# Preln attention kernel: the high parts of u and of the MLP weights move from ScalarE to GpSimd

## The chip, the cores and the metric

One core of one Trainium2 chip runs the whole program. The metric is device time in microseconds (us), and a kernel's time is the median of its runs. TensorE (PE) does the matrix products, VectorE (DVE) and ScalarE (ACT) the elementwise work, GpSimd (POOL) elementwise work too, and SyncE's queue (SP) issues the transfers.

## The reference, cut to what matters

The layer takes x of 1024 tokens by 256 columns. A first block mixes tokens by normalised Fourier products with a running sum; the second is an attention of 16 heads and a gated MLP:

```python
x = x + attn_ref(layernorm(x), W_q, W_kv, W_o)
h = rmsnorm(layernorm(x), ln1_w)
attn = softmax(causal(q @ k.T / 4)) @ v @ Wo.T
mod = 0.1 * tanh(attn @ A)
h = rmsnorm(layernorm(x), ln2_w)
gate = silu(h @ W_in.T + mod * (h @ A) @ B)
out = x + ... + (gate * (h @ W_up.T)) @ W_down.T
```

## The kernel before, in words

The program has three stages. Up to about 80 us it makes the normalised input u (kept turned as `u_t`), q, k and the values, and stacks q and k in three bf16 parts each in `q_stack` and `k_stack`. Then comes attention, up to about 200 us. Then the MLP, with fp32r products that take each operand as a high part and a low part.

Attention runs over eight units (`UNITS`), each one group of four heads by one chunk of 512 queries. A unit has 4 or 8 steps (a block of 128 keys each), and a step is two pairs, so the 48 steps have 96 pairs. For a pair TensorE makes two score products into one of two PSUM buffers `pair` (L767, and on the diagonal a mask product, L773), ScalarE takes the exponents (L1074), and TensorE weighs the values with the two pairs of a step (L793, eight instructions, into `pv`). TensorE starts the scores of pair m only when the exponents of pair m-2 are out of the same buffer. Between the pairs TensorE makes the scores of a later unit once more (L752, into three banks `bank`), of which VectorE takes row maxima (L1278); at the end of a unit VectorE splits the maxima into three bf16 parts, TensorE turns them (L744), ScalarE reads them into `mrows` (L1082) and a DMA puts them into `q_stack`. At the end of a unit ScalarE also copies `pv` out (L944, `read_pv`).

The order of all this is one list, `ORDER`, which a planner in the file computes from fixed costs. Every engine walks through the same list. The planner does not know of the high halves, so the list is the same before and after.

The MLP's operands are split in eight halves (`halves`, number p): 0 and 1 are `u_t` into `u_hi` and `u_lo`, 2 and 3 `w_down`, 4 and 5 `w_up`, 6 and 7 `w_in`; the last four are scaled by `lnw` on the way. A high half is a rounding copy of 128 x 1024 values (`high_half`, L1089, on ScalarE), the low half is what is left (`low_half`, L1323 and L1327, on VectorE). The high halves are written over parts of `q_stack` and `k_stack`, so each may only be made after the last pair that reads those parts: `FREE_AFTER` names the unit. VectorE makes low halves 0, 1 and 4 to 7 right after its last maximum, and 2 and 3 in the MLP. TensorE waits for the six of them before the MLP's first product (L883); it also needs all exponents first.

`split_turns` put the ScalarE copies at chosen pairs m of the list (`HIGH_TURNS`): halves 0 and 1 ahead of the exponents of pairs 44 and 47, 2 and 3 ahead of 60 and 63, 4 to 7 ahead of 68, 71, 74 and 77.

GpSimd's stream ends, in the kernel before, with the split of the small matrix B (L1170 to L1174), at 94.6 us.

Of the kernel before, what the change touches and what calls it, by code (L numbers as in the profile page):

```python
# [34 lines left out]
ALU = mybir.AluOpType  # L35
ACT = mybir.ActivationFunctionType
# [61 lines left out]
UNIT_STEPS = [max(n for n, (unit, _, _) in enumerate(STEPS) if unit == un) + 1 for un in range(len(UNITS))]  # L98
# [8 lines left out]
def last_of_unit(n):  # L107

    return n + 1 in UNIT_STEPS
# [24 lines left out]
RING_USE, PAIR, WEIGH, PROJECT, VALUES, WARM = "ring use", "pair", "weigh", "project", "values", "warm"  # L134
# [101 lines left out]
ORDER = attention_order()  # L236


SPLITS = 8


FREE_AFTER = (3, 3, 4, 4, 5, 5, 5, 5)


def split_turns():

    turns = {}
    for p, unit in enumerate(FREE_AFTER):
        m = 2 * UNIT_STEPS[unit] + 4 + 3 * (p % 2 if unit < 5 else p - 4)
        turns[ORDER.index((PAIR, m))] = p  # L250
    return turns


HIGH_TURNS = split_turns()

PROJECTIONS = [(hf, c, w) for c in range(NC) for hf in range(NI) for w in range(2)]
# [7 lines left out]
MLP_LOADS = 6  # L266
# [15 lines left out]
def seq_preln_kernel(nc, x, xt, wq, wkv, wo_t, ln, fwq_t, fwk_t, fwv, fwo, a, b, win_t, wup_t,  # L282
                     wdown_t, consts, out):
    with ExitStack() as ctx:
        def sb(name, shape, dt=F32):
            return ctx.enter_context(nc.sbuf_tensor(name, shape, dt))
# [30 lines left out]
        def placed(name, shape, base, offset=0):  # L317
# [31 lines left out]
        lnw = sb("lnw", [P, 2, NI])  # L349
# [92 lines left out]
        ld_wo, ld_mask, ld_cst, ld_attn, ld_ln, ld_mlp, ld_b, b_stacked = (  # L442
            sem(f"ld_{n}") for n in ("wo", "mask", "cst", "attn", "ln", "mlp", "b", "b_stacked"))
# [8 lines left out]
        pe_ring, pe_pair, pe_pv = sem("pe_ring"), sem("pe_pair"), sem("pe_pv")  # L452
# [20 lines left out]
        whigh_ready, wsplit_ready = sem("whigh_ready"), sem("wsplit_ready")  # L473
# [113 lines left out]
        def _(pe):  # L587
# [334 lines left out]
            for t in range(NT):  # L922
# [4 lines left out]
                for f in range(NF):  # L927
# [5 lines left out]
        halves = [(u_t, u_hi, u_lo, 0), (u_t, u_hi, u_lo, 1)] + [  # L933
                 (v[0].rearrange("p (i f) d -> p i (f d)", i=NI), v[1][:, :, :].rearrange("p (i f) d -> p i (f d)", i=NI),
                  v[2][:, :, :].rearrange("p (i f) d -> p i (f d)", i=NI), i)
                 for v in ((w_down, w_down_hi, w_down_lo),) for i in range(NI)] + [
                 (w_up, w_up_hi, w_up_lo, 0), (w_up, w_up_hi, w_up_lo, 1),
                 (w_in, w_in_hi, w_in_lo, 0), (w_in, w_in_hi, w_in_lo, 1)]
# [8 lines left out]
        def _(act):  # L947
# [58 lines left out]
            for n in range(NT + 4):  # L1006
# [20 lines left out]
                if 0 <= n - 3 < NT:  # L1027
                    act.wait_ge(var2_ready, n - 2)
                    nc.scalar.activation(stds2[:, n - 3:n - 2], mv2[:, n - 3, 1:2], ACT.Sqrt, bias=eps[:, 1:2],
                                         scale=1 + RMS_EPS).then_inc(std2_ready, 1)  # L1030
                if n == 5:
                    act.wait_ge(pe_wu, 1)
                    act.wait_ge(ld_ln, 16)
                    for i in range(NI):
                        nc.scalar.activation(w_u[:, i, 0:D], b8[7][:, i * D:(i + 1) * D], ACT.Copy,
                                             scale=lnw[:, 0, i:i + 1]).then_inc(wu_ready, 1)
                        nc.scalar.activation(w_u[:, i, D:D + R], a_sb[:, i, :], ACT.Copy,
                                             scale=lnw[:, 1, i:i + 1]).then_inc(wu_ready, 1)
# [42 lines left out]
                    act.wait_ge(max_landed[u - 2], 16)  # L1081
                nc.scalar.copy(mrows[:, u % 2, :], bank[use % RING][0:MROWS * G, :]).then_inc(mrows_ready, 1)  # L1082

            def high_half(p):
                whole, high_of, _, i = halves[p]
                if p == 2:
                    act.wait_ge(ld_mlp, 16 * MLP_LOADS)
                scale = lnw[:, 1, i:i + 1] if p >= 4 else 1.0
                nc.scalar.activation(high_of[:, i, :], whole[:, i, :], ACT.Copy, scale=scale).then_inc(whigh_ready, 1)  # L1089

            for at, (kind, n) in enumerate(ORDER):
                if at in HIGH_TURNS:
                    high_half(HIGH_TURNS[at])
                if kind == RING_USE and USES[n][1] is None:
                    read_rows(n)
                if kind == PROJECT:
                    first_part(n)
                    if n > 2 * NI:
                        second_part(n - 1)
                elif kind == VALUES:  # L1100
                    if n == EARLY_TILES:
                        second_part(2 * NI * NC - 1)
                    read_values(n)
                elif kind == PAIR:
                    weights_of_pair(n)
                    if n == 2 * NSTEP - 2:
                        tanh(0)
                elif kind == WEIGH:
                    if last_of_unit(n):
                        read_pv(act, STEPS[n][0])  # L1110
# [15 lines left out]
        @block.gpsimd  # L1126
        def _(pool):
            nc.gpsimd.memset(eps[:, 0:1], LN_EPS).then_inc(eps_set, 1)
            nc.gpsimd.memset(eps[:, 1:2], LN_EPS * RMS_EPS).then_inc(eps_set, 1)
            pool.wait_ge(eps_set, 2)  # L1130
            pool.wait_ge(centered, 2 * NI)
            nc.gpsimd.memset(k_stack[KROWS:KROWS + MROWS, :, :, :, :].rearrange("p g c j n -> p (g c j n)").bitcast(F32),
                             TWO_MINUS_ONES).then_inc(pool_set, 1)
            pool.wait_ge(pool_set, 1)
            nc.gpsimd.memset(vals[:, :, :, R:VW], 1.0).then_inc(pool_set, 1)

            def add_to_sum(t):
                pool.wait_ge(kvn_ready, t + 1)
                if t >= 2:
                    pool.wait_ge(sum_ready, t - 1)  # L1140
                before = kv_sum[:, t, :] if t >= 2 else qkn[:, 0, D:2 * D]
                nc.gpsimd.tensor_tensor(kv_sum[:, t + 1, :], before, qkn[:, t % 2, D:2 * D], ALU.add).then_inc(sum_ready, 1)

            def scale_attn(w, i):
                nc.gpsimd.tensor_scalar(w[:, i, :], w[:, i, :], lnw[:, 0, i:i + 1], None, ALU.mult)\
                    .then_inc(scaled_attn, 1)

            add_to_sum(1)
            add_to_sum(2)
            pool.wait_ge(ld_ln, 16)  # L1150
            pool.wait_ge(ld_attn, 32)
            scale_attn(f_q, 0)
            add_to_sum(3)
            scale_attn(f_q, 1)
            add_to_sum(4)
            scale_attn(f_k, 0)
            add_to_sum(5)
            scale_attn(f_k, 1)
            add_to_sum(6)
            for n in range(2 * NI * NC):  # L1160
                hf, c, w = PROJECTIONS[n]
                cols = slice(c * BANK, (c + 1) * BANK)
                pool.wait_ge(rest1, n + 1)
                pool.wait_ge(part2, n + 1)
                nc.gpsimd.tensor_tensor(part[w][hf][:, 2, cols], rest[:, n % 2, :], part[w][hf][:, 1, cols],
                                        ALU.subtract).then_inc(part3, 1)

            steps = Counted(pool_steps)
            pool.wait_ge(ld_b, 16)
            pool.wait_ge(pool_steps, steps.mark(nc.gpsimd.tensor_copy(b_parts[:, 0, :], b_sb)))  # L1170
            pool.wait_ge(pool_steps, steps.mark(
                nc.gpsimd.tensor_tensor(b_rest, b_sb, b_parts[:, 0, :], ALU.subtract)))
            pool.wait_ge(pool_steps, steps.mark(nc.gpsimd.tensor_copy(b_parts[:, 1, :], b_rest)))
            nc.gpsimd.tensor_tensor(b_parts[:, 2, :], b_rest, b_parts[:, 1, :], ALU.subtract).then_inc(bparts_ready, 2)  # L1174

        @block.vector
        def _(dve):
# [273 lines left out]
```

## Time and profile before

| what | value |
|---|---|
| median of 3 runs | 279.75 us (279.37 to 280.05) |
| the profiled execution | 279.43 us, of which the span is 277.5 us |
| TensorE busy | 260.7 us, 94% |
| VectorE busy | 189.0 us, 68% |
| ScalarE busy | 148.2 us, 53% |
| GpSimd busy | 32.6 us, 12% |
| granted TensorE clock | 1.0 of full speed in all slices |

The span runs from the first to the last instruction of the program; the 1.9 us beside it lie around the program. A TensorE that is shown busy is not at its peak: its instructions overlap and their ends are modelled, so whether it lost time is read from the starts of its instructions.

### The profile page before, as it was taken

How to read it: one execution, taken by the hardware profiler on the slowest of the kernel's cores; microseconds unless marked ns; L12 is line 12 of the kernel's file. 1: busy time of each engine (PE TensorE's matmuls, PEld its weight loads, DVE VectorE, ACT ScalarE, POOL GpSimd, SP SyncE). 2: the span in 40 equal slices, each digit the busy share in tenths (PEclk: the TensorE clock that was granted, in tenths of full speed). 3: DMA queues.
4: the chain of work that ended last, by engine and by line, in shares of the span. 5: the costliest groups of instructions: out<-in, count | busy, mean ns of one | idle time of the engine just before them, and what ended most of it. 6: DMA issues, size and time to landing. Idle time of an engine off the chain costs nothing.

```text
span 277.5 us, 4742 instructions
## 1 busy us (share of the span) xinstructions
PE 260.7 (94%) x1615; PEld 152.6 (55%) x1615; DVE 189.0 (68%) x639; ACT 148.2 (53%) x257; POOL 32.6 (12%) x30
## 2 busy tenths in 40 slices
PE   3999979979879999999999999999999999999996
PEld 3666746634444443344424533323586777778995
DVE  3078998759959999897869999963564663445111
ACT  2234565544455638648795689997616644434000
POOL 0932421412403600000000000000000000000000
PEclk9999999999999999999999999999999999999999
DMA  6950003597969417800000000000000000000111
GB/s 162 354 186 2 1 0 113 185 328 242 296 205 255 136 28 243 266 2 12 22 3 0 2 3 2 0 4 0 1 2 0 1 0 2 0 0 14 45 41 56
DMA packets 15824, 22.32 MB, mean 80 GB/s; under 512 B 1640, under 2 KB 12872, under 8 KB 15800
## 3 DMA queue, kind: packets, MB, share of 16 engines
q1 hardware_dynamic: 15800, 22.01, 25.5%
q8 instruction: 13, 0.21, 0.3%
q14 instruction: 11, 0.09, 0.1%
HBM read 14.37 MB, written 7.34 MB: 78 GB/s over the span
## 4 chain that ended last, share of the span: by engine, by line
PE 72%; DVE 9%; ACT 7%; DMA 5%; issue 4%; SPq 1%; POOL 1%; ACTq 0%; DVEq 0%; POOLq 0%
PE pair L883 12%; PE pv L793 12%; PE bank L752 11%; PE pair L767 10%; PE bank L929 8%; DMA k_stack<-spread 3%; PE pair L644 3%; ACT region_a L1074 3%; PE pair L773 2%; PE pv L883 2%; PE pair L706 2%; PE bank L599 1%; PE pv L706 1%; PE pair L893 1%; DMA region_a<-in_wq 1%
## 5 line engine op out<-in xcount | busy, mean ns | idle before, releaser
L1278 DVE CUSTOM_DVE_ANT_0 junk<-bank,cst 128x512 bf16<-128x512 f32 (+1 forms) x192 | 95.6, 554 | 14.8 <-PE bank L752 14.1
L1074 ACT ACTIVATE region_a<-pair 128x1024 f32<-128x1024 f32 (+3 forms) x96 | 73.1, 808 | 30.4 <-PE pair L773 23.5
L752 PE MATMUL bank<-k_stack,q_stack 96*128 96x512 bf16 (+1 forms) x192 | 50.2, 330 | 3.1 <-DMA k_stack<-spread 2.8
L767 PE MATMUL pair<-q_stack,k_stack 99*128 99x512 bf16 (+3 forms) x192 | 48.5, 327 | 1.8 <-ACT region_a L1074 1.1
L793 PE MATMUL pv<-region_a,vals 128*32 128x512 f32 (+3 forms) x384 | 41.0, 498 | 0.1
L752 PEld LDWEIGHTS bank<-k_stack,q_stack 96*128 96x128 bf16 x192 | 16.4, 96 | 42.2 <-DVE mpart L1278 30.2
L767 PEld LDWEIGHTS pair<-q_stack,k_stack 99*128 99x128 bf16 x192 | 17.5, 98 | 19.5 <-ACT region_a L1074 11.0
L773 PE MATMUL pair<-later_b,ident_b 128*128 128x128 bf16 x128 | 24.9, 219 | 0.0
L929 PE MATMUL bank<-w_down_hi,hidden 128*128 128x256 f32 x128 | 22.9, 281 | 0.0
L1117 ACT ACTIVATE vals<-pair 128x512 f32<-128x512 f32 x16 | 9.5, 597 | 21.6 <-PE pair L893 21.6
L929 PEld LDWEIGHTS bank<-w_down_hi,hidden 128*128 128x128 f32 x128 | 19.6, 188 | 0.0
L929 PE MATMUL bank<-w_down_lo,hidden 128*128 128x256 f32 x64 | 17.9, 279 | 0.0
L1403 DVE TENSOR_TENSOR vals<-vals,pair 128x512 f32<-128x512 f32 x11 | 7.6, 688 | 13.0 <-ACT vals L1117 13.0
L1278 DVE DVE_READ_ACCUMULATOR2_ANT mpart<- 128x1 f32 x192 | 16.0, 83 | 0.0
L644 PE MATMUL pair<-region_a,x_t 128*128 128x512 f32 x32 | 15.0, 596 | 0.7 <-ACT region_a L951 0.7
L1412 DVE TENSOR_TENSOR region_b<-bank,base 128x256 f32<-128x256 f32 x8 | 3.4, 425 | 17.0 <-PE bank L929 17.0
L793 PEld LDWEIGHTS pv<-region_a,vals 128*32 128x32 f32 x384 | 7.7, 108 | 12.1 <-issue 8.6
L773 PEld LDWEIGHTS pair<-later_b,ident_b 128*128 128x128 bf16 x128 | 12.6, 98 | 2.6
L883 PE MATMUL pair<-u_hi,w_in_hi 128*128 128x512 f32 x32 | 12.9, 404 | 0.0
L883 PE MATMUL pair<-u_hi,w_in_lo 128*128 128x512 f32 x32 | 12.7, 397 | 0.0
L883 PE MATMUL pair<-u_lo,w_in_hi 128*128 128x512 f32 x32 | 12.5, 390 | 0.0
L929 PEld LDWEIGHTS bank<-w_down_lo,hidden 128*128 128x128 f32 x64 | 12.0, 188 | 0.0
(150 smaller groups left out, 399.3 us busy)
## 6 DMA issues: line engine op xcount, KB each, us to landing
spread<-region_c SPq DMA_DIRECT2D x8, 384.0 KB, 2.7
q_stack<-spread SPq DMA_DIRECT2D x8, 384.0 KB, 4.2
k_stack<-spread SPq DMA_DIRECT2D x8, 384.0 KB, 4.9
spread<-region_c SPq DMA_DIRECT2D x8, 256.0 KB, 2.9
x_t<-in_xt SPq DMA_DIRECT2D x2, 512.0 KB, 7.7
region_b<-in_x SPq DMA_DIRECT2D x2, 512.0 KB, 9.0
spread<-region_c SPq DMA_DIRECT2D x8, 128.0 KB, 2.5
region_c<-in_wdown_t SPq DMA_DIRECT2D x2, 512.0 KB, 8.7
```

What stands on the lines that cost most here:

```text
L644: last = nc.tensor.matmul(PSUM_QK[t % 3], x_t[:, i, t * P:(t + 1) * P], spec_w[:, i, :], start=(i == 0), stop=(i == NI - 1))
L706: product = nc.tensor.matmul(PART_BANKS[n % 4], weights[:, i, hf * P:(hf + 1) * P], u_t[:, i, c * BANK:(c + 1) * BANK], start=(i == 0), st ...
L752: nc.tensor.matmul(bank[use % RING][:, 0:keys], q_stack[0:KROWS, c, g, j, i % QT * P:(i % QT + 1) * P], k_stack[0:KROWS, g, k, j, 0:keys], ...
L767: last = nc.tensor.matmul(pair[m % 2][:, e, 0:BANK - q0], k_stack[0:KROWS + MROWS, g, b // QT, j, b % QT * P:(b % QT + 1) * P], q_stack[0: ...
L773: last = nc.tensor.matmul(pair[m % 2][:, e, 0:P], ident_b[:, :], later_b[:, :], start=False, stop=True)
L793: last = nc.tensor.matmul(pv[j * VW:(j + 1) * VW, q0:BANK], vals[:, b, g * G + j, :], probs[:, (m + j // 2) % PRING, j % 2, 0:BANK - q0], ...
L883: last = nc.tensor.matmul(out, w[:, i, cols], act[:, i, toks], start=(i == 0 and k == 0), stop=(stop and i == NI - 1 and k == len(passes) ...
L929: last = nc.tensor.matmul(b8[4 + t % 3][:, 0:D], hidden[f][:, part_h, toks], w[:, f, :], start=(f == 0 and k == 0), stop=(f == NF - 1 and ...
L1074: nc.scalar.activation(probs[:, m % PRING, :, 0:columns], pair[m % 2][:, :, 0:columns], ACT.Exp, scale=HD ** -0.5).then_inc(exp_ready, 1)
L1117: nc.scalar.activation(gate[:, n % 4, :], b8[n % 2], ACT.Silu).then_inc(silu_ready, 1)
L1278: nc.vector.tensor_tensor_reduce(junk[:, use % RING, 0:keys], bank[use % RING][:, 0:keys], cst[:, mask:mask + keys], 1.0, LOWEST, ALU.add, ...
L1403: nc.vector.tensor_tensor(gate[:, n % 4, :], gate[:, n % 4, :], UP_BANKS[n % 3], ALU.mult).then_inc(gated, 1)
```

## The change

ScalarE no longer makes the high halves: `split_turns`, `HIGH_TURNS` and `high_half` go. GpSimd makes all eight, behind the split of B, in the order p = 0 to 7. Each waits for the count of pairs of TensorE (`pe_pair`) that says that the unit of `FREE_AFTER` is through (40, 56 and 64 pairs), half 2 also for the MLP's loads. Halves 0 to 3 are a `tensor_copy`, 4 to 7 a `tensor_scalar` with a per-partition factor.

```diff
-def split_turns():
-
-    turns = {}
-    for p, unit in enumerate(FREE_AFTER):
-        m = 2 * UNIT_STEPS[unit] + 4 + 3 * (p % 2 if unit < 5 else p - 4)
-        turns[ORDER.index((PAIR, m))] = p
-    return turns
-
-HIGH_TURNS = split_turns()
...
-            def high_half(p):
-                whole, high_of, _, i = halves[p]
-                if p == 2:
-                    act.wait_ge(ld_mlp, 16 * MLP_LOADS)
-                scale = lnw[:, 1, i:i + 1] if p >= 4 else 1.0
-                nc.scalar.activation(high_of[:, i, :], whole[:, i, :], ACT.Copy, scale=scale).then_inc(whigh_ready, 1)
-
-            for at, (kind, n) in enumerate(ORDER):
-                if at in HIGH_TURNS:
-                    high_half(HIGH_TURNS[at])
+            for kind, n in ORDER:
...
+            for p in range(SPLITS):
+                whole_of, high_of, _, i = halves[p]
+                pool.wait_ge(pe_pair, 2 * UNIT_STEPS[FREE_AFTER[p]])
+                if p == 2:
+                    pool.wait_ge(ld_mlp, 16 * MLP_LOADS)
+                if p >= 4:
+                    ins = nc.gpsimd.tensor_scalar(high_of[:, i, :], whole_of[:, i, :], lnw[:, 1, i:i + 1], None, ALU.mult)
+                else:
+                    ins = nc.gpsimd.tensor_copy(high_of[:, i, :], whole_of[:, i, :])
+                ins.then_inc(whigh_ready, 1)
```

ScalarE at the start of the fifth unit, in the kernel before: `region_a<-pair` are exponents, `region_b<-pv` is the copy of the last unit's result, `mrows<-bank` the maxima.

```order
144 L944 COPY region_b<-pv 128x512
145 L1082 CAST mrows<-bank4 12x512
146 L1089 ACTIVATE u_hi_56<-u_t 128x1024
147 L1074 ACTIVATE region_a<-pair0 128x1024
148 L1074 ACTIVATE region_a<-pair1 128x1024
149 L1074 ACTIVATE region_a<-pair0 128x1024
150 L1089 ACTIVATE u_hi_56<-u_t 128x1024
151 L1074 ACTIVATE region_a<-pair1 128x1024
```

The same place after the change (the line numbers are those of the changed file).

```order
144 L931 COPY region_b<-pv 128x512
145 L1069 CAST mrows<-bank4 12x512
146 L1061 ACTIVATE region_a<-pair0 128x1024
147 L1061 ACTIVATE region_a<-pair1 128x1024
148 L1061 ACTIVATE region_a<-pair0 128x1024
149 L1061 ACTIVATE region_a<-pair1 128x1024
```

The two copies into `u_hi` are gone from between the exponents; the other six go in the same way, and the orders of TensorE and VectorE do not change.

The end of GpSimd's stream after the change; in the kernel before it stopped behind the last row of `region_d<-region_d`.

```order
22 L1148 CAST region_d<-region_d 16x1024 [waits ld_b]
23 L1150 TENSOR_TENSOR region_d<-region_d 16x1024 [waits pool_steps]
24 L1151 CAST region_d<-region_d 16x1024 [waits pool_steps]
25 L1152 TENSOR_TENSOR region_d<-region_d 16x1024 [waits pool_steps]
26 L1162 CAST u_hi<-u_t 128x1024 [waits pe_pair] x2
27 L1162 CAST w_down_hi<-region_c 128x1024 [waits ld_mlp,pe_pair]
28 L1162 CAST w_down_hi<-region_c 128x1024 [waits pe_pair]
29 L1160 TENSOR_SCALAR w_up_hi<-region_c,lnw 128x1024 [waits pe_pair] x2
30 L1160 TENSOR_SCALAR w_in_hi<-region_c,lnw 128x1024 [waits pe_pair] x2
```

All eight stand at the end of the queue, and nothing of GpSimd is behind them.

## Rows read from the trace of the kernel before

**Rows 1.** The high halves' line: duration ns min/median/max, first and last start.
```profile
L1089 ACT ACTIVATE u_hi<-u_t x2: 1039/1045/1051, 138.5 to 142.2; 128x1024 fp32r<-128x1024 f32 x2
L1089 ACT ACTIVATE w_down_hi<-region_c x2: 1047/1050/1052, 159.7 to 162.5; 128x1024 fp32r<-128x1024 f32 x2
L1089 ACT ACTIVATE w_up_hi<-region_c,lnw x2: 1141/1156/1171, 169.0 to 172.9; 128x1024 fp32r<-128x1024 f32 x2
L1089 ACT ACTIVATE w_in_hi<-region_c,lnw x2: 1133/1142/1152, 177.1 to 180.5; 128x1024 fp32r<-128x1024 f32 x2
```

**Rows 2.** Busy time by stretch (PE, PEld, DVE, ACT, POOL, then clock and DMA).
```profile
170.00:180.00 10.00, 9.87 (x72) 3.19 (x68) 9.08 (x31) 9.66 (x12) 0.00 (x0) 1.00 0.01 2
```

**Rows 3.** The chain that ended last, at two places: start us, us, what.
```profile
138.63 0.84 ACT u_hi L1089
...
140.54 0.60 PE pair L767 x2
...
169.04 1.17 ACT w_up_hi L1089
```

**Rows 4.** Timeline of TensorE around the first high half: start us, us, instruction.
```profile
138.32 1.07 PE L793 MATMUL pv<-region_a,vals 128*32 128x512 f32 x8
139.32 0.77 PE L752 MATMUL bank<-k_stack,q_stack 96*128 96x512 bf16 x3
...
141.08 1.06 PE L793 MATMUL pv<-region_a,vals 128*32 128x512 f32 x8
142.08 0.66 PE L752 MATMUL bank<-k_stack,q_stack 96*128 96x512 bf16 x3
142.57 0.81 PE L767 MATMUL pair<-q_stack,k_stack 99*128 99x512 bf16 x3
```

**Rows 5.** Timeline of TensorE, four full-width score products in a row, twice.
```profile
163.77 1.03 PE L767 MATMUL pair<-q_stack,k_stack 99*128 99x512 bf16 x4
...
171.37 1.33 PE L767 MATMUL pair<-q_stack,k_stack 99*128 99x512 bf16 x4
```

**Rows 6.** Timeline of TensorE, a weighing and the next scores, twice.
```profile
181.29 0.85 PE L793 MATMUL pv<-region_a,vals 128*32 128x384 f32 x8
182.18 0.23 PE L767 MATMUL pair<-q_stack,k_stack 99*128 99x128 bf16 x1
...
198.08 0.85 PE L793 MATMUL pv<-region_a,vals 128*32 128x384 f32 x8
198.87 0.23 PE L767 MATMUL pair<-q_stack,k_stack 99*128 99x128 bf16 x1
```

**Rows 7.** Timeline of VectorE behind the first high half; in brackets its idle time before.
```profile
142.50 0.69 DVE L1278 CUSTOM_DVE_ANT_0 junk<-bank,cst 128x512 bf16<-128x512 f32 x1 [0.97 <-PE bank L752]
```

**Rows 8.** GpSimd's groups by form: busy us, mean ns, idle before.
```profile
L1170 POOL CAST region_d<-region_d 16x1024 bf16<-16x1024 f32 x1 | 1.0, 1029 | 14.9 <-DMA region_d<-in_b 14.9
L1172 POOL TENSOR_TENSOR region_d<-region_d 16x1024 f32<-16x1024 f32 x1 | 2.1, 2125 | 0.1
L1145 POOL TENSOR_SCALAR region_e<-region_e,lnw 128x256 f32<-128x256 f32 x4 | 3.7, 926 | 0.0
```

**Rows 9.** VectorE's additions of PSUM and SBUF operands, one beside GpSimd (timeline), eight alone.
```profile
28.58 0.73 POOL L1142 TENSOR_TENSOR region_b<-region_b,region_a 128x256 f32<-128x256 f32 x1 [3.27 <-DVE region_a L1218]
...
28.75 0.41 DVE L1251 TENSOR_TENSOR base<-region_b,bank 128x256 f32<-128x256 f32 x1
...
L1412 DVE TENSOR_TENSOR region_b<-bank,base x8: 423/425/426, 255.2 to 274.9; 128x256 f32<-128x256 f32 x8
```

**Rows 10.** Timeline: last exponents of the sixth unit, two low halves, first MLP product.
```profile
163.47 0.38 ACT L1074 ACTIVATE region_a<-pair 128x256 f32<-128x256 f32 x1
...
179.87 2.47 DVE L1323 SCALAR_TENSOR_TENSOR w_up_lo<-region_c,lnw,w_up_hi 128x1024 fp32r<-128x1024 f32 x2
182.26 2.47 DVE L1323 SCALAR_TENSOR_TENSOR w_in_lo<-region_c,lnw,w_in_hi 128x1024 fp32r<-128x1024 f32 x2
...
200.52 0.50 PE L883 MATMUL pair<-u_hi,w_up_hi 128*128 128x512 f32 x1
```

## The prediction, as it was put on record

> **What bounds the kernel now.** I read the line of the high halves first. Its eight copies take 1.04 to 1.17 us each, and they stand between 138.5 and 181.6 us, in the second half of attention [rows 1]. Their sum is 2 x 1.045 + 2 x 1.050 + 2 x 1.156 + 2 x 1.142 = 8.8 us. That is what ScalarE is relieved of, and it is an upper limit that nobody should take for the answer. Next I asked whether ScalarE is what attention waits for there. The table by stretches shows how close the three engines are: between 170 and 180 us TensorE is at 9.87 of 10 us, ScalarE at 9.66 and VectorE at 9.08 [rows 2]. A share that full doesn't say who leads. The chain that ended last does: it runs over TensorE for nearly all of this stage, and of the eight copies it crosses only two, the first into `u_hi` with 0.84 us and the first into `w_up_hi` with 1.17 us [rows 3]. The other six lie beside TensorE's work. The reader is to see that only at these two places does the chain leave TensorE for a copy, and that at the first it comes back with the scores at 140.54.
>
> A length on the chain is not yet a gain, since with the copy gone the next wait decides. So I worked out how long TensorE really stood, by comparing starts of the same sequence with and without the copy.
>
> **The change part by part.** First, the removal from ScalarE, at four places.
>
> At 140.54 TensorE starts scores 140.54 - 138.32 = 2.22 us after the start of the weighing; one step later the same sequence (weighing, three products for the maxima, scores) takes 142.57 - 141.08 = 1.49 us [rows 3, 4]. The three products of the first are wider (0.77 against 0.66 us, 0.11 us of work), so TensorE stood for 2.22 - 1.49 - 0.11 = 0.62 us. The copy of 1.05 us in front of the exponents that these scores wait for is longer than that, so without it the scores can start as soon as TensorE is free. Term: -0.62 us.
>
> At 171.37 four full score products in a row take 1.33 us, where the same four take 1.03 us at 163.77 [rows 5]. TensorE stood for 0.30 us, between the second and the third, with the copy of 1.17 us at 169.04 ahead of the exponents that the third waits for [rows 3]. Term: -0.30 us.
>
> At 182.18 the scores start 182.18 - 181.29 = 0.89 us after a weighing of 384 columns; at 198.08, with no copy near, it is 0.79 us [rows 6]. Term: -0.10 us, behind the last copy.
>
> At the other five copies (the second of `u_hi`, both of `w_down_hi`, the second of `w_up_hi`, the first of `w_in_hi`) I find no start of TensorE that is later than in an undisturbed step. Nothing is gained there: what hides them is TensorE's own work, of which a full weighing alone takes 139.32 - 138.32 = 1.0 us [rows 4], as long as a copy. Term: 0.
>
> Sum: -1.02 us.
>
> Second, does the gain stay? Behind the first wait TensorE shares a ring of three banks with VectorE, which could take the place of ScalarE. VectorE was itself idle for 0.97 us before its maximum at 142.50, waiting for TensorE [rows 7]. A TensorE that is 0.62 us earlier thus finds a free bank, and VectorE's idle time shrinks to 0.35 us. Later VectorE is nearly full, but its work starts when TensorE's products come, so it moves with it. After its last maximum only TensorE, ScalarE and the rows of maxima are left, and those too come earlier because `mrows` is no longer behind a copy. The MLP and its tail follow TensorE one for one. I count nothing back. If VectorE's backlog did swallow the first wait, only 0.40 us would remain.
>
> Third, what GpSimd gets. No row shows it copying 128 x 1024 values. The nearest is a cast of 16 x 1024 in 1.03 us; from above, a two-operand operation of that length takes 2.13 us. I take 1.03, since the width in columns is the same and it is a cast. The scaled ones have one row, 0.93 us for 256 columns: bounds 0.93 us (only fixed cost) and 3.70 us (four times that). I take 0.93 + 768 x 1.03 / 1024 = 1.70 us [rows 8]. All eight are then 4 x 1.03 + 4 x 1.70 = 10.9 us of a GpSimd that was idle from 94.6 us.
>
> Whether they are late: the last wait, for 64 pairs, is over before the last exponents of the sixth unit start at 163.47. Halves 0 to 3 wait for 40 and 56 pairs, which come a unit or more earlier, so the four scaled ones start at about 163.5 and end at 170.3 by my value, at 178.3 by the upper bound. VectorE reads halves 4 and 5 from 179.87 on and 6 and 7 from 182.26 on [rows 10]. Even with TensorE and VectorE 1 us earlier and the upper price, halves 4 and 5 (done by 170.9) and 6 (by 174.6) are there in time, and 7 by 3 us. And should VectorE wait for one, TensorE needs the low halves only at 200.52 us, 15.8 us after the last of them ended (182.26 + 2.47) [rows 10]. Behind the waiting instruction on GpSimd stands nothing but the next halves. The new waits cost 0. The waits are on a count that TensorE already raised for ScalarE, so TensorE gets no instruction.
>
> Fourth, GpSimd beside VectorE. The maxima read one operand from PSUM and one from SBUF. An addition at L1251, of the same kind of operands, ran at 28.75 us wholly beside a GpSimd operation on all 128 partitions and took 0.41 us; the same at L1412, with GpSimd idle, took 0.425 us [rows 9]. So the rows show no slowdown, and I take 0. This ties to the one rule that speaks against the change. The Trainium skill, page "GPSIMD Engine Reference", section "Key points", says that GpSimd shares its SBUF interfaces with VectorE and contends with instructions of two SBUF inputs or in a two-port mode. By that rule the maxima stay as they are and only the low halves, which read two SBUF operands, could be stretched, where 15.8 us of room hide it; the sum by it is the same -1.02 us. No row shows a two-SBUF operation of VectorE beside GpSimd.
>
> The sum against the profiled execution: 279.43 - 1.02 = 278.4 us (span 277.5 to 276.5). The median of the runs shown lies 0.3 us above the profiled one, so 279.75 - 1.0 = 278.7 us.
>
> **The rivals.**
>
> *The chain's whole length comes back.* If the exponents that follow the two copies matter beyond the next wait, the gain is what the chain shows, 0.84 + 1.17 = 2.0 us [rows 3], which gives 277.7 us. Against it: TensorE stood for 0.62 and 0.30 us and no more at these places. Chance 0.12. That all 8.8 us come back (271 us) I give nothing, because six copies are not on the chain.
>
> *The gain is given back in attention.* VectorE, at 9.08 of 10 us between 170 and 180 us, may take over the wait: its maxima, then its split of them, gate TensorE at a unit's end. Then the first term goes and 0.3 to 0.4 us stay, 279.35 us, within 0.2% of before. For it: three engines nearly full in step. Against: the idle 0.97 us at the right place. Chance 0.22.
>
> *The high halves aren't taken off the path, only moved on it.* If the GpSimd operation with a per-partition factor cost far more than its bound of 3.70 us, the halves would be late for VectorE and in the end for TensorE. The point from which it decides is 200.5 - 163.5 - 2.5 = 34.5 us for four, 8.6 us each; at 10 us each the kernel would take 5.5 us more. Chance 0.01, as it needs twice the upper bound.
>
> *Slower: GpSimd's traffic slows the maxima.* The place is 163 to 176 us, where VectorE is at 9 tenths or more. With 1.70 us each, the scaled halves lie beside 6.8 us of it, with the upper bound beside all 13 us. If VectorE's operations grew by a quarter over 13 us it would lose 3.2 us, minus 10 - 9.08 = 0.9 us of idle time [rows 2], and with the 1.0 us gained the kernel would end 1.3 us later, at 281.0 us. It turns the sign at 1.9 us lost, 15% over 13 us. Against it stand the equal rows of L1251 and L1412. The page named above has the rule with operands that would exclude the maxima. Chance 0.09.
>
> **How the numbers follow.** What a measurement of this kernel can tell from no change is about 0.2%, 0.56 us. The forecast (1.0 us, its own range 277.9 to 279.2) has 0.56, the longer gain 0.12, the gain given back 0.22, the slower ones 0.10. All of the long gain and nearly all of the forecast count as faster, 0.65, a little of the forecast falls below 0.56 us and goes with the given-back case to "same", 0.27; slower 0.08, since some of the slowdown case would only eat the gain. The range reaches from the chain's length less a little scatter of the runs, 277.6, to the no-gain case with the upper edge of the runs, 279.9.
>
> **What would show it right or wrong.** In the changed kernel's trace ScalarE's busy time falls from 148.2 to about 139.4 us and GpSimd's rises from 32.6 to about 43.5 us. The scores at 140.5 start 1.6 us after their weighing, not 2.2; four full score products near 171 us take 1.03 us; the last low half has ended some 15 us before the first MLP product, which starts at 199.5 us. The maxima of 512 columns stay at 0.69 us beside GpSimd's work. From 200 us on all is as before, 1.0 us earlier. I am wrong if the first MLP product moves by less than 0.5 us or more than 1.5 us: in the one case some VectorE wait at a unit's end has grown by what ScalarE's lost, in the other there were waits on the exponents that comparing starts didn't show.

## The result, and the profile after

The changed kernel takes 277.76 us (median of 6 runs, 277.24 to 278.75), the kernel before 279.54 us on the same rounds (278.83 to 280.05). The ratio is 0.9947, interval 0.993 to 0.9964: faster, by 1.0 to 2.0 us. A second set with more runs (below) gives 0.9972, 0.9958 to 0.9986. Both intervals hold 0.996, which is 1.13 us, and that is what the trace gives to the change.

The profiled execution has a span of 275.5 us, 2.06 us less than before. I read first where those 2.06 us lie, by comparing the start of each of TensorE's 1615 matmuls in the two traces, since their order is the same. Most of a microsecond is there before attention starts. This is the timeline of TensorE in the first 10 us of the changed kernel (start, us, instruction, idle time before).

```profile
4.36 3.58 PE L586 MATMUL bank<-cst,region_a 128*128 128x128 f32 x16 [4.36 <-DMA region_a<-in_wq]
7.78 1.95 PE L592 MATMUL bank<-cst,minus 128*128 128x128 f32 x16
```

And of the kernel before:

```profile
4.27 3.75 PE L599 MATMUL bank<-cst,region_a 128*128 128x128 f32 x16 [4.27 <-DMA region_a<-in_wq]
7.82 2.69 PE L605 MATMUL bank<-cst,minus 128*128 128x128 f32 x16
```

The change touches nothing here, and yet the second sixteen take 1.95 us in the one and 2.69 us in the other. In both traces TensorE's starts are 0.213 us apart at first and 0.111 us apart later; the switch comes at 7.67 us in one and at 9.31 us in the other. The first weighing of attention then starts at 84.22 us after and at 85.15 us before. So a difference of 0.93 us in the spans is older than the change's first effect. For the rest of this document the measure is the stretch from the first weighing to the first MLP product, two starts of TensorE in one trace:

| stretch | before | after |
|---|---|---|
| first weighing starts | 85.15 us | 84.22 us |
| first MLP product starts | 200.52 us | 198.46 us |
| between them | 115.37 us | 114.24 us |
| from there to the end of the span | 76.99 us | 76.99 us |

The change is worth 1.13 us, forecast 1.02 us. The difference of the two traces, start by start inside the stretch, is a staircase with four steps and flat between them: 0 up to the scores at 140.54 us (before's time), 0.61 from there, 0.91 from the third score product near 172.10, 1.02 from 182.18 and 1.13 from 182.53.

The first two steps, in the timeline of TensorE after, answer to [rows 4] and [rows 5]:

```profile
137.40 1.07 PE L780 MATMUL pv<-region_a,vals 128*32 128x512 f32 x8
138.40 0.77 PE L739 MATMUL bank<-k_stack,q_stack 96*128 96x512 bf16 x3
139.01 0.60 PE L754 MATMUL pair<-q_stack,k_stack 99*128 99x512 bf16 x2
...
169.83 1.03 PE L754 MATMUL pair<-q_stack,k_stack 99*128 99x512 bf16 x4
```

From weighing to scores it is 139.01 - 137.40 = 1.61 us and was 2.22 us; four scores take 1.03 us and took 1.33 us. The third step answers to [rows 6], 180.23 - 179.45 = 0.78 us in place of 0.89:

```profile
179.45 0.85 PE L780 MATMUL pv<-region_a,vals 128*32 128x384 f32 x8
180.23 0.23 PE L754 MATMUL pair<-q_stack,k_stack 99*128 99x128 bf16 x1
```

GpSimd's timeline shows the eight copies (start, us, instruction, idle time before):

```profile
131.89 2.03 POOL L1162 CAST u_hi<-u_t 128x1024 fp32r<-128x1024 f32 x2 [38.15 <-PE pair L760]
151.53 2.03 POOL L1162 CAST w_down_hi<-region_c 128x1024 fp32r<-128x1024 f32 x2 [17.61 <-PE pair L760]
161.06 5.67 POOL L1160 TENSOR_SCALAR w_up_hi<-region_c,lnw 128x1024 fp32r<-128x1024 f32 x2 [7.51 <-PE pair L760]
166.71 5.67 POOL L1160 TENSOR_SCALAR w_in_hi<-region_c,lnw 128x1024 fp32r<-128x1024 f32 x2
```

A plain copy takes 1.04 us, a scaled one 2.85 us. All are done by 172.4 us, ahead of VectorE's low halves, whose timeline answers to [rows 10]:

```profile
175.75 2.35 DVE L1316 TENSOR_TENSOR u_lo<-u_t,u_hi 128x1024 fp32r<-128x1024 f32 x2
178.03 2.48 DVE L1312 SCALAR_TENSOR_TENSOR w_up_lo<-region_c,lnw,w_up_hi 128x1024 fp32r<-128x1024 f32 x2
180.42 2.48 DVE L1312 SCALAR_TENSOR_TENSOR w_in_lo<-region_c,lnw,w_in_hi 128x1024 fp32r<-128x1024 f32 x2
```

The table by stretches between 170 and 180 us, beside [rows 2], shows ScalarE down from 9.66 to 7.12 us and TensorE full:

```profile
170.00:180.00 10.00, 10.00 (x81) 3.62 (x79) 9.44 (x28) 7.12 (x10) 2.38 (x1) 1.00 0.00 1
```

The page's row of busy times reads:

```profile
PE 259.3 (94%) x1615; PEld 151.8 (55%) x1615; DVE 189.0 (69%) x639; ACT 140.8 (51%) x249; POOL 47.9 (17%) x38
```

### The profile page after: what moved, and what is told of

It is laid out like the page before. It is cut to its first block, busy times and chain, and to the rows that moved or that the text cites. A ratio compares the mean times of both kernels' runs of the same rounds, so it can differ in the third digit from the quotient of the medians.

```text
span 275.5 us, 4743 instructions
## 1 busy us (share of the span) xinstructions
PE 259.3 (94%) x1615; PEld 151.8 (55%) x1615; DVE 189.0 (69%) x639; ACT 140.8 (51%) x249; POOL 47.9 (17%) x38
## 4 chain that ended last, share of the span: by engine, by line
PE 75%; DVE 9%; DMA 5%; ACT 5%; issue 3%; SPq 1%; POOL 1%; DVEq 0%; POOLq 0%; ACTq 0%
PE pv L780 13%; PE pair L870 12%; PE bank L739 12%; PE pair L754 11%; PE bank L916 8%; DMA k_stack<-spread 3%; PE pair L631 3%; PE pair L760 2%; PE pv L870 2%; PE pair L693 2%; ACT region_a L1061 2%; PE pv L693 1%; PE bank L586 1%; PE pair L880 1%; DMA region_a<-in_wq 1%
## 5 line engine op out<-in xcount | busy, mean ns | idle before, releaser
L1143 POOL TENSOR_TENSOR region_c<-rest,region_c 128x512 bf16<-128x512 f32 x8 | 9.2, 1157 | 21.7 <-ACT region_c L977 21.6
```

## The experiments

Each kernel below left one profiled execution. The stretch repeats to 0.02 us in executions of the same program (115.37 twice for before, 114.24, 114.22 and, with another start, 114.21 for after), so one profile is enough for effects of 0.1 us. Whole times of single executions are not used, for the reason seen at the start of the program.

**One half at a time.** Four kernels move one half each, a fifth the remaining four. The halves on GpSimd get a semaphore of their own, and VectorE waits for the one that belongs to its half. The copies left on ScalarE wait for the MLP's loads from half 2 on, each by itself, since half 2 may be gone from there:

```diff
+ON_POOL = (0,)          # (4,), (7,), (6,), (1, 2, 3, 5)
...
-                if at in HIGH_TURNS:
+                if HIGH_TURNS.get(at, ON_POOL[0]) not in ON_POOL:
                     high_half(HIGH_TURNS[at])
...
-                dve.wait_ge(whigh_ready, p + 1)
+                if p in ON_POOL:
+                    dve.wait_ge(pool_high, ON_POOL.index(p) + 1)
+                else:
+                    dve.wait_ge(whigh_ready, len([q for q in range(p + 1) if q not in ON_POOL]))
```

> Only half 0 (the first copy into u_hi) moves to GpSimd, the other seven stay on ScalarE. Measure: the stretch from the first weighing to the first MLP product, 115.37 us before and 114.24 us in the changed kernel. My theory (a copy costs what TensorE stood behind it): 0.62 us less, 114.75 us, all of it gained at the scores at 140.5. Rival (the chain's length of the copy comes back): 0.84 us less, 114.53 us. Rival (the gain of an early wait is given back at the unit's end): 115.3 us.

> Only half 4 (the first copy into w_up_hi) moves to GpSimd. My theory: the stretch from the first weighing to the first MLP product falls by 0.30 us to 115.07 us, at the scores near 171 us. Rival (the chain's length): by 1.17 us to 114.20 us.

> Only half 7 (the last copy, into w_in_hi) moves to GpSimd. The changed kernel gained 0.21 us between the scores at 180 and at 182.5 us where I had counted 0.10. If both parts come from this last copy, the stretch from the first weighing to the first MLP product falls by 0.21 us to 115.16 us. If the second 0.11 us is the wait for the last rows of maxima, which stood behind half 6, it falls by 0.10 us to 115.27 us.

> Only half 6 (the first copy into w_in_hi, ahead of the last copy of the rows of maxima) moves to GpSimd. If the rows of maxima are what the scores at 182.5 us wait for, the stretch from the first weighing to the first MLP product falls by 0.11 us to 115.26 us; if the last copy alone does it, nothing moves, 115.37 us.

> The halves 1, 2, 3 and 5 move to GpSimd, 4.3 us of ScalarE's work; 0, 4, 6 and 7 stay. My theory: no start of TensorE was late behind these four, so the stretch from the first weighing to the first MLP product stays at 115.37 us, within 0.05. Rival (ScalarE's work between the exponents counts by its length): up to 4.3 us less.

| halves moved | stretch, us | gain, us | steps in it |
|---|---|---|---|
| 0 | 114.74 | 0.63 | 0.61 at 140.54 |
| 4 | 115.06 | 0.31 | 0.31 at 172.10, down to 0.09 at 175.12, then 0.19 and 0.30 |
| 7 | 115.15 | 0.22 | 0.11 at 182.18, 0.11 at 182.53 |
| 6 | 115.15 | 0.22 | the same |
| 1, 2, 3, 5 | 115.37 | 0.00 | none |
| all eight | 114.24 | 1.13 | |

Half 0 is the first term to 0.01 us, and it stays: neither the chain's 0.84 us nor a giving back. The four of no effect carry 4.3 us of ScalarE's work and give nothing. Half 4 gives its 0.30 us at the place forecast, but then the next copy (half 5) stands in front of the exponents that the scores at 175.12 need, and takes 0.21 us of it back; the timeline of TensorE in that kernel shows the third score product 0.50 us behind the second instead of 0.28:

```profile
174.20 0.38 PE L769 MATMUL pair<-q_stack,k_stack 99*128 99x512 bf16 x1
...
174.47 0.38 PE L769 MATMUL pair<-q_stack,k_stack 99*128 99x512 bf16 x1
...
174.97 0.39 PE L769 MATMUL pair<-q_stack,k_stack 99*128 99x512 bf16 x1
```

That loss is made up at the end, where the exponents were late anyway: halves 6 and 7 give 0.22 us each when moved alone, and 4 too has its last 0.2 us there, though moved together all three take these 0.22 us only once. The waits at 182.18 and 182.53 us come from one backlog of ScalarE, and moving half 4, 6 or 7 alone empties it. Half 5, moved together with 1, 2 and 3, doesn't; why, no run shows. My guess that the rows of maxima were behind a part of it is not needed: moving half 7, which stands behind them in ScalarE's queue, removes both steps. Both are waits for exponents. In the timeline of ScalarE in the kernel before, two exponents follow the last copy:

```profile
180.51 1.13 ACT L1089 ACTIVATE w_in_hi<-region_c,lnw 128x1024 fp32r<-128x1024 f32 x1
181.56 0.83 ACT L1074 ACTIVATE region_a<-pair 128x512 f32<-128x512 f32 x2
```

The first ends at 182.13 us, and the scores at 182.18 wait for it. The second ends at 182.39 us, and the trace has TensorE's wait ahead of the scores at 182.53 released at 182.40.

**The same work at other places of ScalarE.** Nothing moves to GpSimd; six of the eight copies (all but halves 2 and 3) go to other pairs of the list.

```diff
-        m = 2 * UNIT_STEPS[unit] + 4 + 3 * (p % 2 if unit < 5 else p - 4)
+        m = (47, 50, 60, 63, 71, 74, 77, 79)[p]
```

> The kernel before, with all copies left on ScalarE but at other pairs: 47, 50, 60, 63, 71, 74, 77 and 79 in place of 44, 47, 60, 63, 68, 71, 74 and 77. If it is the place ahead of a waited-for exponent that costs, not the work, most of the gain comes without GpSimd: 0.62 + 0.30 us, the stretch is about 114.5 us. If it is ScalarE's 8.8 us of work that costs, the stretch stays at 115.37 us.

The stretch is 114.63 us, so 0.74 us of the 1.13 come without GpSimd: 0.61 at 140.54, 0.30 at 172.10 as in the changed kernel, and then some is given back among the last copies, which stand closer now. In ScalarE's timeline the exponents follow `mrows` at once and the copy comes at 141.21, behind which no start of TensorE is late:

```profile
137.78 0.57 ACT L1082 CAST mrows<-bank 12x512 bf16<-12x512 f32 x1
138.26 3.05 ACT L1074 ACTIVATE region_a<-pair 128x1024 f32<-128x1024 f32 x3
141.21 1.05 ACT L1089 ACTIVATE u_hi<-u_t 128x1024 fp32r<-128x1024 f32 x1
```

It was the place of two copies that cost, not ScalarE's load.

**More work for GpSimd.** Every copy is made twice, with a wait for the first between them.

```diff
+                for again in range(2):
...
+                    if again == 0:
+                        pool.wait_ge(pool_steps, steps.mark(ins))
```

> The changed kernel with every GpSimd copy made twice: GpSimd is then at work from 161 to about 184 us, beside all of the last unit's maxima and beside VectorE's low halves, which read two SBUF operands. My theory (GpSimd's work costs nothing while it is in time): the stretch stays at 114.24 us, the maxima of 512 columns stay at 688 ns. Rival (GpSimd's traffic slows VectorE): the maxima grow, and the stretch with them. The low halves of u (1218 ns alone) show whether two SBUF operands suffer.

The stretch is 116.86 us, 2.6 us more than in the changed kernel and 1.5 more than before: my expectation missed. But it wasn't the maxima: those of 512 columns keep 688 ns. Start by start against the changed kernel, all of it is lost at three turns of the maxima at a unit's end (in the changed kernel's time): at 135.41, 1.12 us late, of which 0.74 stay; at 156.43, 0.34 us more; at 175.47, 1.55 us more. The timeline of VectorE ahead of the last:

```profile
175.39 0.17 DVE L1304 TENSOR_TENSOR mpart<-mpart 128x16 f32<-128x16 f32 x1
175.60 0.93 DVE L1305 CAST mparts<-mpart 128x16 bf16<-128x16 f32 x1
176.56 0.17 DVE L1306 TENSOR_TENSOR mrest<-mpart,mparts 128x16 f32<-128x16 f32 x1
176.77 0.98 DVE L1307 CAST mparts<-mrest 128x16 bf16<-128x16 f32 x1
177.78 0.17 DVE L1308 TENSOR_TENSOR mparts<-mrest,mparts 128x16 bf16<-128x16 f32 x1
...
180.66 3.26 DVE L1315 SCALAR_TENSOR_TENSOR w_up_lo<-region_c,lnw,w_up_hi 128x1024 fp32r<-128x1024 f32 x2
```

A cast of 16 columns, 0.17 us in the changed kernel, takes 0.93 and 0.98 us while GpSimd is at work, and the tensor-tensor operations around them keep 0.17 us. At the first place the two casts take 0.59 and 0.90 us. At the second the casts come too late to meet GpSimd, but the tensor-tensor operation ahead of them, 0.17 us in the changed kernel too, meets it. The timelines of GpSimd and VectorE there:

```profile
155.46 1.04 POOL L1163 CAST w_down_hi<-region_c 128x1024 fp32r<-128x1024 f32 x1
...
156.02 0.51 DVE L1304 TENSOR_TENSOR mpart<-mpart 128x16 f32<-128x16 f32 x1
156.56 0.17 DVE L1305 CAST mparts<-mpart 128x16 bf16<-128x16 f32 x1
```

The time by which these instructions were stretched is the delay of the turns to 0.02 us: 0.42 + 0.72 us at the first place, 0.34 at the second, 0.75 + 0.80 at the last. This is the slowdown rival after all, in instructions that I had not looked at.

**The same work, a microsecond later.** To see whether it is the meeting and not the amount, GpSimd's first two copies wait for 42 pairs and not 40.

```diff
-                pool.wait_ge(pe_pair, 2 * UNIT_STEPS[FREE_AFTER[p]])
+                pool.wait_ge(pe_pair, 42 if p < 2 else 2 * UNIT_STEPS[FREE_AFTER[p]])
```

> The changed kernel with GpSimd's two copies into u_hi held until 42 pairs, not 40: the same work, about 1.1 us later, so that the second copy (about 134.1 to 135.1 us) lies over VectorE's first cast of the split of the maxima, which starts near 134.45. In the run with every copy twice such casts of 128 x 16 took 0.59 to 0.98 us and not 0.17, each until GpSimd's instruction was over. If it is this meeting that costs, the cast takes about 0.65 us here, TensorE's turn of the maxima is about 0.48 us late and the stretch grows by 0.1 to 0.5 us over 114.24. If the doubled run lost time by the amount of GpSimd's work, nothing moves here.

Timeline of GpSimd and of VectorE in this kernel:

```profile
132.66 2.02 POOL L1162 CAST u_hi<-u_t 128x1024 fp32r<-128x1024 f32 x2 [39.27 <-PE pair L754]
...
134.07 0.64 DVE L1302 CAST mparts<-mpart 128x16 bf16<-128x16 f32 x1
134.75 0.17 DVE L1303 TENSOR_TENSOR mrest<-mpart,mparts 128x16 f32<-128x16 f32 x1
134.95 0.17 DVE L1304 CAST mparts<-mrest 128x16 bf16<-128x16 f32 x1
```

The cast that lies over GpSimd's copy takes 0.64 us, to 134.71, and the copy ends at 134.68; the next cast, with GpSimd idle, takes 0.17 us. So it is the meeting that stretches the cast. Beside GpSimd's plain copies each stretched instruction, here and in the doubled kernel, ends 0.03 us after the copy that it met (134.71, 135.04, 136.18, and 156.53 for the tensor-tensor operation). Beside the scaled copies that holds for one cast (176.53, the copy's end at 176.50), but not for the next, though my expectation says it of each: it ends at 177.75, and the copy that it met runs on to 179.45.

```profile
176.59 2.86 POOL L1161 TENSOR_SCALAR w_in_hi<-region_c,lnw 128x1024 fp32r<-128x1024 f32 x1
```

How long an instruction stands beside a scaled copy is thus open. TensorE's turn of the maxima is 0.44 us late, as expected, but the stretch is 114.29 us, only 0.05 us more: TensorE had stood there for other reasons, and by 138.7 us the delay is made up. That the meeting stretches the cast and delays the turn is shown; its price at this place was too high in my expectation. In the changed kernel it is missed narrowly: its copies end at 133.92 us and the first cast starts at 134.45.

```profile
134.45 0.17 DVE L1302 CAST mparts<-mpart 128x16 bf16<-128x16 f32 x1
134.66 0.17 DVE L1303 TENSOR_TENSOR mrest<-mpart,mparts 128x16 f32<-128x16 f32 x1
134.87 0.17 DVE L1304 CAST mparts<-mrest 128x16 bf16<-128x16 f32 x1
```

**The scaled copies late.**

```diff
-                pool.wait_ge(pe_pair, 2 * UNIT_STEPS[FREE_AFTER[p]])
+                pool.wait_ge(pe_pair, 2 * UNIT_STEPS[FREE_AFTER[p]] if p < 4 else 82)
```

> The changed kernel with the four scaled copies waiting for 82 pairs, not 64: they start near 181.6 us and end near 193 us, the last low half near 194.3 us, still 4 us ahead of the first MLP product at 198.5. As the prediction had it (15.8 us of room up to that product), the stretch stays at 114.24 us. Rival: the room is smaller, because VectorE's work by token stands behind the low halves in its queue and TensorE's third turn of the result (192.2 us) waits for it; then TensorE stands there for about 2.8 us and the stretch is about 117 us.

The stretch is 119.18 us, 4.9 us more. The 15.8 us of room that the prediction gave the low halves were wrong. Timeline of VectorE and TensorE:

```profile
191.92 2.13 DVE L1312 SCALAR_TENSOR_TENSOR w_in_lo<-region_c,lnw,w_in_hi 128x1024 fp32r<-128x1024 f32 x1 [0.69 <-POOL w_in_hi L1160]
194.74 1.28 DVE L1312 SCALAR_TENSOR_TENSOR w_in_lo<-region_c,lnw,w_in_hi 128x1024 fp32r<-128x1024 f32 x1 [0.69 <-POOL w_in_hi L1160]
195.94 0.25 DVE L1346 RECIPROCAL linv<-bank 128x16 f32<-128x16 f32 x1
...
196.80 0.63 PE L795 MATMUL bank<-cst,region_b 128*128 128x128 f32 x4 [3.33 <-DVE onorm L1347]
```

VectorE's work by token stands behind the low halves, and TensorE's third turn of the result waits for it: TensorE stood for 3.33 us. Two things made it dearer than the 2.8 us of the rival. The copies started at 183.4 us, later than I put it (1.11 us of that is the start of the program, 85.33 against 84.22 us), and a scaled low half beside GpSimd took 2.13 us and not 1.28. And behind the idle time the granted clock fell, by the table of stretches of this kernel:

```profile
195.00:197.00 2.00, 0.20 (x2) 0.23 (x3) 1.93 (x4) 0.00 (x0) 0.00 (x0) 1.00 0.00 0
197.00:199.00 2.00, 2.00 (x16) 1.17 (x18) 1.90 (x6) 0.81 (x1) 0.00 (x0) 0.62 0.00 0
199.00:201.00 2.00, 2.00 (x10) 0.34 (x11) 0.72 (x2) 0.81 (x1) 0.00 (x0) 0.53 0.00 0
```

The trace's record has the lower of the two levels (1.2 of 2.4 GHz) from 197.48 to 200.89 us, from 0.7 us after TensorE's start at 196.80 that ended the 3.33 us of standing. Score products of 384 columns take 0.53 us there, where they took 0.33. Start by start against the kernel before, a gain of 1.12 us turns into a loss of 2.28 us at the third turn, which is 3.4 us, and 1.5 us more are lost between there and the next turn, at the low clock. Together that is the 4.9 us.

**The start of the program.** The two profiled kernels differed by 0.93 us before attention. Three kernels, timed in five rounds: the changed one again, the one before again, and the changed one with seven matmuls on a cleared buffer, put where TensorE waits for the first weights.

```diff
+            nc.vector.memset(junk[:, 0:2, :], 0.0).then_inc(warm_set, 1)
...
+            pe.wait_ge(warm_set, 1)
+            for _ in range(7):
+                nc.tensor.matmul(b8[0], junk[:, 0, 0:P], junk[:, 1, :], start=True, stop=True)
             spectral_weights()
```

> The changed kernel once more. The two profiles differ by 2.06 us at the end of attention, but 0.83 us of that was there by 10 us, before anything that the change touches: TensorE's matmuls at the start went from 0.213 to 0.111 us apart eight instructions earlier. If that moment changes from execution to execution, the change is worth the 1.13 us of the attention stretch, and the ratio of medians over more runs is about 0.996. If the early gain belongs to the changed kernel, the ratio is about 0.993.

> The kernel before, unchanged, as a second name: ratio 1.000 within 0.002. Its profile is one more look at when the first matmuls go from 0.213 to 0.111 us apart; the theory of chance says that this moment differs from that of the first profile of the same program, and the 115.37 us of the attention stretch repeats within 0.05 us.

> The changed kernel with seven matmuls of 512 columns on a cleared buffer ahead of the first transfer's landing, where TensorE stood idle for 4.2 us. If the slow spacing at the start goes by what TensorE did before, the 32 matmuls of the spectral weights run at 0.111 us apart from the start or soon after, the first exponents come up to 1 us earlier than in the changed kernel and execution times scatter less; the attention stretch stays 114.24 us, the ratio is about 0.993. If the start is held by the landing of the weights and by VectorE's means instead, nothing moves against the changed kernel.

| kernel | median, us (runs) | ratio to before | interval | switch to 0.111 us apart, us | first weighing, us | stretch, us |
|---|---|---|---|---|---|---|
| after, again | 278.07 (12) | 0.9972 | 0.9958 to 0.9986 | 9.92 | 85.49 | 114.22 |
| before, again | 279.03 (12) | 1.0002 | 0.9985 to 1.0019 | 8.88 | 84.76 | 115.37 |
| after, with seven matmuls | 277.17 (7) | 0.9939 | 0.9916 to 0.9963 | 4.82 | 83.17 | 114.21 |

The kernel before was at 278.79 us in these rounds (24 runs). This time the changed kernel has the late switch and the kernel before the early one: the moment goes by the execution, not by the kernel. Over the thirteen profiles without the added matmuls it lies between 7.33 and 9.92 us, and the first weighing between 83.86 and 85.59 us. The 0.93 us of the first comparison are chance. In these profiles the stretch of a kernel and the 77.0 us behind it repeat to a few hundredths, so a part of the scatter of whole times comes from the start too.

With the added matmuls the sixteen of the first group take 2.19 us, where the two timelines above have 3.58 and 3.75:

```profile
1.43 3.17 PE L815 MATMUL pair<-junk 128*128 128x512 bf16 x7 [1.43 <-DVE junk L1177]
...
4.40 2.19 PE L587 MATMUL bank<-cst,region_a 128*128 128x128 f32 x16
6.42 1.95 PE L593 MATMUL bank<-cst,minus 128*128 128x128 f32 x16
9.18 3.24 PE L632 MATMUL pair<-region_a,x_t 128*128 128x512 f32 x7 [0.81 <-DMA x_t<-in_xt]
```

The sixteen of the second group are done at 8.4 us (9.7 us in the changed kernel's timeline above), and then the landing of `x_t` takes over at 9.18. This is the fastest kernel of the study, 277.17 us. Against the kernel before it is shown faster; against the changed kernel the intervals overlap, and in its one profile the first weighing starts 0.7 to 2.4 us earlier (83.17 us) than in the thirteen others. Its runs don't scatter less (276.20 to 278.62): that part of the expectation isn't borne out.

## Why the prediction was right

**The first term**, 0.62 us at the scores at 140.54: 0.61 in the changed kernel, 0.63 when half 0 moves alone. Comparing the starts of one sequence with and without the copy gave the size to a hundredth. The chain's 0.84 us would have been wrong.

**The second term**, 0.30 us near 171 us: 0.30, and 0.31 for half 4 alone.

**The third term** was mis-sized: "Term: -0.10 us, behind the last copy" was 0.22 us. The first 0.11 us were the ones I saw at 182.18. The other 0.11 us, at the next scores (182.53), I missed because I compared just one pair of starts there and stopped.

**The term of 0 for the other copies** has to be read with care. Halves 1, 2, 3 and 5 give exactly 0.00 us. Half 6 gives 0.22 us when moved alone, where the prediction listed it at nothing; with half 7 moved too it adds nothing (0.61 + 0.30 + 0.22 = 1.13).

**The gain stays**: right. VectorE's idle time before the same maximum is 0.34 us (forecast 0.35), the steps of the staircase are never given back, and the 76.99 us from the first MLP product to the end are the same in both.

**GpSimd's price**: casts 1.04 us, forecast 1.03: the copy of 128 partitions took as long as the cast of 16. The scaled copies were 2.85 us, forecast 1.70, within the bounds of 0.93 and 3.70. The sum was 15.6 us in place of 10.9. It was in time: halves 4 and 5 were done 11.3 us before VectorE read them (166.7 against 178.0), 6 and 7 with 8.0 us to spare (172.4 against 180.4).

**"TensorE needs the low halves only at 200.52 us, 15.8 us after the last of them ended"** was a wrong step that did no harm. It left out what is queued behind the low halves on VectorE. TensorE's third turn of the result needs that work, and it comes long before the MLP. The late kernel shows it: its last low half ended at 196.0 us, 3.5 us before the first MLP product would have been due (85.33 + 114.24 = 199.57), and still 4.9 us were lost. The changed kernel uses none of this room.

**GpSimd beside VectorE**: "So the rows show no slowdown, and I take 0" was right for the kernel and wrong as a statement on VectorE. I had checked only the kind of operation that fills its time. The split's casts of 128 x 16, and once its tensor-tensor operation, take up to 0.98 us in place of 0.17 when they meet GpSimd's work. Here the split misses it by 0.5 us at the first place and by 1.7 and 1.9 us at the other two (153.56 to 155.27, 172.38 to 174.31). That is luck: the prediction doesn't look at the split's instructions, and the rival that I gave 0.09 was nearer than its number. How much it would have taken depends on the meeting: one cast late by 0.47 us cost 0.05 us, the doubled copies cost 2.6 us.

"No row shows a two-SBUF operation of VectorE beside GpSimd" was an oversight. The trace of the kernel before has one, with both operands in `region_d`, in the timelines of GpSimd and VectorE:

```profile
48.31 2.27 POOL L1165 TENSOR_TENSOR region_c<-rest,region_c 128x512 bf16<-128x512 f32 x2 [6.23 <-ACT region_c L990]
...
49.96 0.75 DVE L1238 TENSOR_TENSOR region_d<-region_d 128x112 f32<-128x112 f32 x1
```

The same line takes 0.27 us in its seven other turns, and all fourteen profiles have the 0.75 us at this place.

The Trainium skill's page "GPSIMD Engine Reference", section "Key points", names contention with VectorE's instructions in a two-port mode or with two SBUF inputs. The prediction applied only the second half, and only to the low halves, though the split's tensor-tensor operations have two SBUF inputs as well. The first half agrees with the casts, if they ran in such a mode, which no trace here names. The second half agrees with L1238, with the split's operation at 156.02 and with five of the six scaled low halves that met GpSimd (2.06 to 2.13 us against 1.28). It doesn't agree with the sixth (1.28 us from 182.64 in the doubled kernel), nor with the plain ones: `u_lo`, two SBUF operands, took 1.22 us each beside GpSimd there, as alone. What decides is not shown.

**The signs named ahead**: ScalarE's busy time is 140.8 us (forecast 139.4; each copy had overlapped its neighbour by about 0.1 us at either end, so less than their sum went), GpSimd's 47.9 (43.5), the first MLP product at 198.46 us (199.5, of which 0.93 is the start of the program). By my own rule a product more than 1.5 us earlier would have made me wrong; it was 2.06 us, and only the look at the first 10 us shows that the rule should have been put on the stretch.

**The median**: the first comparison gives 1.78 us (279.54 - 277.76), more than forecast, and the second 0.72 us (278.79 - 278.07), less. The 1.13 us of the trace lie between, within both intervals. The first median, 277.76 us, is only 0.16 us above the lower end of the stated range (277.6). Of the 0.9 us by which it lies below the forecast of 278.7 the change explains 0.1 (1.13 against 1.02); the rest is scatter of the executions, in the profiles above all their start.

## What to carry to other kernels

Work out what an instruction costs on a busy engine from how late its waiter starts, against the same sequence without it, and not from its length on the chain: of 8.8 us taken off ScalarE 1.13 came back, and moving the copies along ScalarE's own queue gave 0.74 of that. Before giving work to GpSimd, look at VectorE's smallest instructions at the moments when others wait for them, not only at the ones that fill its time. Room for a late result ends at the first thing queued behind its user. And compare two profiles from a common point of the program: here the start alone moves by up to 1.7 us from execution to execution.

## What the runs showed of the hardware

- A VectorE cast of 128 x 16 from SBUF to SBUF took 0.17 us with GpSimd idle, and 0.59, 0.64 and 0.90 us over a GpSimd plain copy, 0.93 and 0.98 us over a scaled one. The first four ended 0.03 us after GpSimd's instruction, the fifth 1.7 us before the end of the one it met. The maxima, with one operand in PSUM, kept their time beside GpSimd.
- VectorE's tensor-tensor operations with two SBUF operands are mixed beside GpSimd: 0.51 us in place of 0.17 (128 x 16, over a plain copy), 0.75 in place of 0.27 (128 x 112, over a tensor-tensor operation), and no change over scaled copies (128 x 1024 in 1.22 us, 128 x 16 in 0.17 us).
- VectorE's scaled subtraction with a per-partition factor and two SBUF operands took 2.06 to 2.13 us in five of six meetings with GpSimd's scaled copy, 1.28 us in the sixth and alone. One GpSimd scaled copy took 3.93 us beside VectorE's in place of 2.84.
- GpSimd's copy with a per-partition factor, 128 x 1024 fp32, takes 2.85 us, its plain copy 1.04 us.
- At the start of the program TensorE's small matmuls ran 0.213 us apart, later 0.111 us, and the switch came between 7.33 and 9.92 us. With matmuls from 1.43 us on it came at 4.82 us. The views show a granted clock of 1.00 in these stretches only because the trace has no record of it before the switch: the first record, at full clock, begins at 9.36 us in the kernel before, at 7.64 us in the changed one and at 4.89 us with the seven matmuls. So the wider spacing fits the lower level, which no record shows there.
- After an idle time of 3.33 us in attention the granted clock fell to the lower level, from 197.48 to 200.89 us.
